# fp32 values for five groups of x, f16 key pairs from one fp32 transpose, and a new order of work in a two-layer graph attention kernel

## The diff under test

Values of x stay fp32 for groups 0 to 4 (before 0 to 2). Keys stay fp32 for group 0 alone. Groups 1 to 4 are transposed once in fp32; ScalarE copies the transpose to the f16 high part, and the vector engine subtracts that from the transpose for the low part. Squares of y move to ScalarE for groups 2 to 7 (before 4 to 6). The inputs are laid out in DRAM as one block for each group. SyncE's loads get a table of their own. All tables of order are new. The hooks named `warm` and the function `square_x` on ScalarE are there but their tables are empty.

```diff
-F32_GROUPS = 3
+F32_KEYS = (0,)
+F32_VALUES = (0, 1, 2, 3, 4)
...
-    split_x=[None, None, None, 7, 35, 39, 49, 59],
+    split_x=[None, None, None, None, None, 37, 52, 61],
...
-    split_yT=[72, 97, 123, 123, 126, 133, 153, 178],
-    split_yv=[72, 101, 115, 126, 126, 162, 210, 213],
-    square_y=[None, None, None, None, 142, 180, 198, None],
+    split_yT=[-45, -42, 76, 123, 124, 145, 163, 172],
+    split_yv=[83, 91, 96, 120, 188, 188, 200, 267],
+    square_y=[None, None, 122, 124, 134, 142, 150, 164],
...
-    low_x=[None, None, None, -3, 24, 31, 43, 52],
+    low_keys=[None, -15, -12, 5, 12, None, None, None],
+    low_x=[None, None, None, None, None, 22, 29, 44],
...
-    sum_y=[58, 70, 81, 88, None, None, None, 204],
-    max_y=[111, 111, 120, 123, 132, 197, 197, 222],
+    sum_y=[62, 83, None, None, None, None, None, None],
+    max_y=[97, 115, 124, 129, 132, 135, 150, 165],
...
-    inv_y=[158, 174, 176, 228, 246, 261, 287, 287],
+    inv_y=[83, 149, 163, 180, 237, 238, 274, 279],
...
+DMA_AT = dict(
+    x=[None, 34, 36, 62, 62, 62, 73, 90],
+    adj=[115, 116, 140, 146, 178, 181, 190, 197],
+    w=[-37],
+    y=[183, 213, 239, 240, 280, 283, 283, 299],
+    yT=[72, 99, 159, 207, 215, 246, 282, 295],
+)
...
-            load_x(1)
-            load_x(2)
-            load_adj(0)
-            load_x(3)
-            load_adj(1)
-            for g in range(4, NG):
-                load_x(g)
-                load_adj(g - 2)
...
+            def load_y(g):
+
+                if fp32_values(g):
                     sp.wait_ge(products_done, last_with[g] + 1)
                 else:
                     sp.wait_ge(*split_low(g))
                 sp.wait_ge(x_ss, g + 1)
-                sp.dma_start(rows[:, group(g), 0:D], y_keys[:, group(g), :]).then_inc(y_in[g], 16)
+                sp.dma_start(rows[:, group(g), 0:D], y_keys[g]).then_inc(y_in[g], 16)
...
             def copy_keys(g):
                 act.wait_ge(x_turned, g + 1)
-                if g < NF:
-                    nc.scalar.activation(keys32[:, g, :], T[g % 2][:, :], ACT.Copy).then_inc(x_keys_ready, 1)
+                if fp32_keys(g):
+                    nc.scalar.activation(keys32[:, k32.index(g), :], T[g % 2][:, :], ACT.Copy).then_inc(
+                        x_keys_ready, 1)
+                elif mixed(g):
+                    nc.scalar.activation(keys[0][:, 0, kcols(g)], T[g % 2][:, :], ACT.Copy).then_inc(x_keys_ready, 1)
                 else:
                     nc.scalar.activation(keys[0][:, :, kcols(g)], turned(g % 2), ACT.Copy).then_inc(x_keys_ready, 1)
...
+            def low_keys(g):
+                dve.wait_ge(x_turned, g + 1)
+                dve.wait_ge(x_keys_ready, g + 1)
+                nc.vector.tensor_tensor(keys[0][:, 1, kcols(g)], T[g % 2][:, :], keys[0][:, 0, kcols(g)],
+                                        ALU.subtract).then_inc(x_keys_low, 1)
...
-    two_layers(nc, dram("x_keys", [P, N // P, D]), dram("x_own", [P, Q // P, D]), dram("y_keys", [P, N // P, D]),
+    two_layers(nc, dram("x_keys", [G, P, T, D]), dram("x_own", [P, T, D]), dram("y_keys", [G, P, T, D]),
-               dram("yT", [D, N]), dram("adjT", [P, N // P, Q]), dram("WT", [D, D]), dram("bias", [D]), dram("b", [1]),
+               dram("yT", [G, D, Q]), dram("adjT", [G, P, T, Q]), dram("WT", [D, D]), dram("bias", [D]), dram("b", [1]),
```

More of the change, by code:

```diff
@@ L36 @@
 SPLIT_FROM = (12, 20)
-F32_GROUPS = 3
 F32_STEPS = (16, 17, 20, 31)
-TENSOR_AT = dict(
[L45 to L50, removed]
+F32_KEYS = (0,)
+F32_VALUES = (0, 1, 2, 3, 4)
+WARM = 4
+WARM_FIRST = 0
+WARM_SECOND = 0
+TENSOR_AT = dict(
+    warm=[],
+    turn_keys=[None, -6, 4, 25, 35, 61, 65, 78],
+    turn_att=[108, 141],
+    project=[110, 142],
+    turn_q1=[127, 160],
+    products=[38, 40, 62, 62, 69, 79, 84, 89, 93, 99, 100, 115, 120, 122, 127, 135, 157, 163, 175, 184, 195,
+        207, 215, 217, 231, 234, 262, 262, 262, 275, 275, 296],
@@ L51 @@
 )
 SCALAR_AT = dict(
-    rectify_x=[None, None, -1, None, None, None, None, None],
-    split_x=[None, None, None, 7, 35, 39, 49, 59],
[L56 to L59, removed]
+    square_x=[None, None, None, None, None, None, None, None],
+    rectify_x=[None, None, -8, None, None, None, None, None],
+    split_x=[None, None, None, None, None, 37, 52, 61],
@@ L60 @@
+    copy_q0=[-45],
+    split_q0=[-57],
+    copy_keys=[None, -38, 7, 23, 34, 48, 60, 64],
+    exps=[9, 16, 27, 39, 41, 41, 52, 61, 70, 74, 80, 94, 102, 106, 116, 122, None, None, None, None, None, None,
         None, None, None, None, None, None, None, None, None, None],
-    split_yT=[72, 97, 123, 123, 126, 133, 153, 178],
-    split_yv=[72, 101, 115, 126, 126, 162, 210, 213],
-    square_y=[None, None, None, None, 142, 180, 198, None],
-    copy_att=[100, 128],
+    split_yT=[-45, -42, 76, 123, 124, 145, 163, 172],
@@ L65 @@
+    split_yv=[83, 91, 96, 120, 188, 188, 200, 267],
+    square_y=[None, None, 122, 124, 134, 142, 150, 164],
+    copy_att=[101, 131],
     copy_att_T=[102, 135],
-    split_q1=[123, 155],
-    values_0=[-59],
+    split_q1=[122, 159],
+    values_0=[-63],
 )
 VECTOR_AT = dict(
[L71 to L75, removed]
@@ L85 @@
[L85 to L97, removed]
+    low_keys=[None, -15, -12, 5, 12, None, None, None],
+    low_yT=[48, 89, 125, 125, 128, 143, 175, 181],
+    low_yv=[82, 86, 95, 124, 196, 208, 235, 245],
+    low_q0=[-25],
+    stats_x=[None, -70, -70, -57, -51, -36, -13, 9],
@@ new lines @@
+    mean_x=[None, -69, -68, -50, -25, -15, 5, 20],
+    var_x=[-70, -68, -58, -32, -14, -1, 6, 26],
+    norm_x=[None, -58, -55, -12, -1, 4, 25, 38],
+    square_x=[None, -41, -3, 10, 24, 28, 38, 54],
+    low_x=[None, None, None, None, None, 22, 29, 44],
+    scale_x=[-24, -5, 4, 22, 28, 40, 53, 71],
+    sum_y=[62, 83, None, None, None, None, None, None],
+    max_y=[97, 115, 124, 129, 132, 135, 150, 165],
+    low=[None, None, None, None, None, None, None, None, 72, 79, 82, None, None, 111, 117, 122, None, None, 150,
+        167, None, 177, 186, 198, 198, 220, 220, 229, 229, 244, 244, None],
@@ L98 @@
+    sum_1=[90, 127],
+    residual=[96, 131],
+    stats_1=[98, 131],
+    mean_1=[101, 131],
+    square_1=[107, 135],
+    max_1=[111, 135],
+    make_q1=[117, 138],
+    low_q1=[121, 146],
+    half_1=[129, 276],
+    base_1=[135, 300],
+    centre_1=[101, 132],
+    var_1=[108, 133],
+    make_q0=[-63],
 )
 POOL_AT = dict(
-    rstd_x=[-46, -45, -45, -22, 26, 78, 80, 98],
-    inv_x=[-59, -5, 11, 28, 34, 90, 122, 147],
-    inv_y=[158, 174, 176, 228, 246, 261, 287, 287],
-    rstd_1=[212, 279],
@@ L105 @@
-    len_1=[169, 231],
+    rstd_x=[-59, -59, -47, -47, -30, -30, -8, 55],
+    inv_x=[-61, -37, -24, 11, 34, 68, 82, 83],
+    inv_y=[83, 149, 163, 180, 237, 238, 274, 279],
+    rstd_1=[173, 260],
+    len_1=[116, 219],
+)
[5 more added lines that the diff above has]
+    yT=[72, 99, 159, 207, 215, 246, 282, 295],
 )
@@ L113, in two_layers @@
 def two_layers(nc, x_keys, x_own, y_keys, yT, adjT, WT, bias, b, out):
-    NT, D = x_keys.shape[1], x_keys.shape[2]
+    D = x_keys.shape[3]
+    NT = x_keys.shape[0] * x_keys.shape[2]
     N = NT * P
-    Q = adjT.shape[2]
+    Q = adjT.shape[3]
     SUB = Q // P
@@ L125, in two_layers @@
     YSLOTS = 4
+    FREE = HALF * (D + 1)
     full = lambda layer, t: (layer, t, 2, 0, SUB)
@@ L132, in two_layers @@
     MID, MIDB = SPLIT_FROM
-    NF = F32_GROUPS
+    fp32_keys = lambda g: g in F32_KEYS
+    fp32_values = lambda g: g in F32_VALUES
+    k32 = [g for g in range(NG) if fp32_keys(g)]
+    k16 = [g for g in range(NG) if not fp32_keys(g)]
+    v16 = [g for g in range(NG) if not fp32_values(g)]
     steps = ([full(0, t) for t in range(0, MID, 2)]
@@ L147, in two_layers @@
     last_with = [max(i for i in range(NS) if steps[i][0] == 0 and steps[i][1] // GT == g) for g in range(NG)]
-    is32 = lambda i: i in F32_STEPS if steps[i][0] else steps[i][1] // GT < NF
+    is32 = lambda i: i in F32_STEPS if steps[i][0] else fp32_values(steps[i][1] // GT)
     by_act = lambda g: SCALAR_AT["rectify_x"][g] is not None
+    nz = lambda g: sum(not by_act(k) and fp32_values(k) for k in range(1, g + 1))
     nth = lambda g, first=0: sum(by_act(k) == by_act(g) for k in range(first, g + 1))
-    tables = (TENSOR_AT, SCALAR_AT, VECTOR_AT, POOL_AT)
+    tables = (TENSOR_AT, SCALAR_AT, VECTOR_AT, POOL_AT, DMA_AT)
     beats = [b for at in tables for when in at.values() for b in when if b is not None]
@@ L161, in two_layers @@
         adj = sb("adj", [P, NT, Q], F32)
-        keys32 = sb("keys32", [P, NF, GC], F32)
-        keys = [sb(f"keys{l}", [P, 2, N - (NF * GC if l == 0 else 0)], F16) for l in range(2)]
-        vals = [sb(f"vals{l}", [P, 2, NT - (NF * GT if l == 0 else 0), VC], F16) for l in range(2)]
+        keys32 = sb("keys32", [P, max(1, len(k32)), GC], F32)
+        keys = [sb("keys0", [P, 2, len(k16) * GC], F16), sb("keys1", [P, 2, N], F16)]
```

(107 more changed lines are left out.)

20 lines of the change are left out of this document (8 added, 12 removed).

## What the kernel has to compute

```python
def layer0(x, A_shape, W, bias, b):            # x here is relu(layernorm(x))
    y = jnp.linalg.norm(x, axis=-1, keepdims=True)
    A = x @ x.T / (y @ y.T) * b
    A = jnp.tanh(A / 8.0) * 8.0
    A = jnp.exp(A) * A_shape
    A = A / jnp.sum(A, axis=-1, keepdims=True)
    return (A @ x) @ W.T + bias

def layer1(x, y, adj):                         # x here is relu(layernorm(x))
    cos = _l2norm(x) @ _l2norm(y).T
    P = jax.nn.softmax(cos + (1.0 - adj) * NEG, axis=-1)
    return 0.5 * (P @ y) + 0.5 * x

x = x + layer0(relu(layernorm(x)), adj, W, bias, b)
x = x + layer1(relu(layernorm(x)), y, adj)     # x, y 4096x128, adj 4096x4096, fp32
```

## Where the time went without the edit

| what | value |
|---|---|
| time, median of 3 runs | 135.11 us (134.77 to 136.22) |
| profiled execution | 135.7 us, span of its slowest core 134.2 us |
| busy over the span | TensorE 82%, vector 86%, ScalarE 67%, GpSimd 29% |
| vector engine, 20 to 30 and 45 to 60 us | 10.00 of 10, 14.52 of 15 us |
| TensorE, 45 to 60 us | 14.90 of 15 us |
| f16 score matmul, 512 columns, start to start at 104 us | 0.21 to 0.22 us |
| fp32 products of one step; f16 products of one step | 2.00 us; 24 matmuls 0.06 us apart |
| squares of one y group on ScalarE | four of 335 ns and four reads of 226 ns, 0.29 us apart |
| DMA issue to landing, x groups and adjacency groups | 11.4 and 14.1 us |

### Profiler output for the unedited kernel

The page is one execution under the profiler, slowest core; times in us unless marked ns, Lnnn a source line. Parts: engine busy times, 40 slices in busy tenths (PEclk is TensorE's granted clock), DMA queues, the critical chain, the costliest instruction groups (busy, mean ns, idle before and its releaser), DMA issues.

```text
span 134.2 us, 3478 instructions; the slowest of 8 cores (129.9 to 134.2 us)
## 1 busy us (share of the span) xinstructions
PE 109.9 (82%) x1062; PEld 90.0 (67%) x1062; DVE 115.6 (86%) x353; ACT 89.5 (67%) x191; POOL 39.0 (29%) x42
## 2 busy tenths in 40 slices
PE   0143979899399999999893998999999929999990
PEld 0122343476389998999692996989999514778980
DVE  0757699997999899999999699999999947879953
ACT  2115179999489999999899378967988145335100
POOL 4051474653163311000007660070000990500000
PEclk9999999999869999999999599999999995999999
DMA  3788999992393096890022008100000000000002
GB/s 85 179 245 241 327 349 297 339 359 107 77 272 125 19 269 217 220 295 8 0 76 88 2 6 189 46 0 5 0 0 7 0 0 0 5 0 0 5 0 81
DMA packets 10966, 15.23 MB, mean 114 GB/s; under 512 B 579, under 2 KB 8900, under 8 KB 9924
## 3 DMA queue, kind: packets, MB, share of 16 engines
q1 hardware_dynamic: 10512, 14.62, 36.1%
q10 hardware_dynamic: 436, 0.39, 0.8%
HBM read 14.75 MB, written 0.26 MB: 112 GB/s over the span
## 4 chain that ended last, share of the span: by engine, by line
PE 36%; DVE 21%; issue 17%; DMA 8%; ACT 8%; POOL 4%; SPq 1%; DVEq 1%; ACTq 0%; POOLq 0%
DMA rows<-x_keys 8%; PE S L375 5%; PE S L377 5%; PE S L376 5%; PE O L410 5%; PE O L412 5%; PE O L414 5%; DVE wts_lo L722 4%; POOL key_scale L903 4%; PE O L405 3%; ACT wts L510 3%; DVE squares L647 3%; DVE wts L715 2%; DVE squares_y L685 2%; DVE rows L615 2%
## 5 line engine op out<-in xcount | busy, mean ns | idle before, releaser
L715 DVE TENSOR_TENSOR wts<-adj,wts 128x1024 f32<-128x1024 f32 x32 | 38.8, 1217 | 4.1 <-ACT wts L517 4.0
L410 PE MATMUL O<-vals,wts 128*128 128x129 f16 x176 | 32.3, 227 | 2.3 <-DVE wts_lo L722 2.3
L517 ACT ACTIVATE wts<-S,key_scale 128x256 f32<-128x256 f32 (+1 forms) x52 | 23.1, 538 | 14.4 <-PE O L414 7.1
L412 PE MATMUL O<-vals,wts 128*128 128x128 f16 x176 | 32.2, 224 | 0.0
L414 PE MATMUL O<-vals,wts_lo 128*128 128x129 f16 x176 | 32.1, 225 | 0.0
L375 PE MATMUL S<-q_T,keys 128*128 128x256 f16 (+1 forms) x92 | 27.4, 298 | 3.0 <-ACT wts L517 2.9
L377 PE MATMUL S<-q_T,keys 128*128 128x256 f16 (+1 forms) x92 | 27.4, 298 | 0.0
L376 PE MATMUL S<-q_T,keys 128*128 128x256 f16 (+1 forms) x92 | 27.4, 298 | 0.0
L722 DVE TENSOR_TENSOR wts_lo<-wts 128x1024 f16<-128x1024 f32 x22 | 26.5, 1218 | 0.0
L903 POOL TENSOR_TENSOR key_scale<-sq_len,neg_half 128x4 f32<-128x4 f32 x8 | 14.4, 1803 | 40.7 <-DVE sq_len L692 40.7
L510 ACT ACTIVATE wts<-S,key_scale 128x256 f32<-128x256 f32 (+1 forms) x52 | 23.3, 532 | 0.6 <-PE S L377 0.6
(11 more groups left out here) (84 smaller groups left out, 139.1 us busy)
## 6 DMA issues: line engine op xcount, KB each, us to landing
adj<-adjT SPq DMA_DIRECT2D x8, 1024.0 KB, 14.1
rows<-y_keys SPq DMA_DIRECT2D x8, 256.0 KB, 3.9
y_T<-yT SPq DMA_DIRECT2D x8, 256.0 KB, 4.2
rows<-x_keys SPq DMA_DIRECT2D x7, 256.0 KB, 11.4
out<-x_res ACTq DMA_DIRECT2D x2, 128.0 KB, 1.7
x_res<-x_own SPq DMA_DIRECT2D x1, 128.0 KB, 2.6
x_res<-x_own ACTq DMA_DIRECT2D x1, 128.0 KB, 2.8
w_T<-WT SPq DMA_DIRECT2D x1, 64.0 KB, 11.5
```

The costliest lines, as they stand in the source:

```text
L410: nc.tensor.matmul(o, hi[:, c], v[:, 0, 0:D + 1], start=first and j == 0 and u % HALF == 0, stop=False, skip_group_check=True)
L412: nc.tensor.matmul(o[:, 0:D], hi[:, c], v[:, 1, 0:D], start=False, stop=False, skip_group_check=True)
L517: last = nc.scalar.activation(e[:, c], S[i % 2][:, c], ACT.Exp, scale=key_scale[1][:, t0 + j:t0 + j + 1])
L715: nc.vector.tensor_tensor(w, adj[:, t0:t0 + n, u0 * P:(u0 + un) * P], w, ALU.mult).then_inc(wts_ready, 1)
```

## A guess before measuring

The first layer was taken as bounded by vector engine and TensorE together, so savings count only where both lose time. 135.1 - 3.5 (first layer) - 2.5 (second-layer root wait) = 129.1 us, range 125.5 to 132.5.

## Measured

Faster: a run takes 6.2% less time than it did.

The kernel takes 127.34 us (126.28 to 128.68), before 135.17 on the same chip; the ratio is 0.938, with a 95% interval from 0.928 to 0.949. The profiled execution has a slowest core of 124.6 us. In one profile further down, that of the new work in the old order placed a second time, one die ran at a lower clock than the other, and its marks are those of cores 0 to 3.

A forecast was written before the change was run, and what follows sets the result against it.

The forecast's parts named there:

- this wait: Second layer: scores waited for GpSimd's 5.00 us root, TensorE stood 2.7 us; earlier squares and maxima give back about 2.5 us.
- forecast 3.5: First layer: smaller TensorE gaps near 34 and 71 us together with the vector engine cut save above 3.5 us.
- the vector work taken out: First layer, vector engine: low parts and y squares leave, low-key subtractions and rectifying passes come; net about 4.5 us less.
- the vector gaps filled at the start: Before 17 us: with all x loaded ahead of the adjacency, statistics fill the vector engine's gaps; no separate size.
- TensorE's own work: First layer: f16 keys save 2.4 us, fp32 products of groups 3 and 4 cost 2.0; almost nothing net.
- The risk named for the other side: Queued y loads and six ScalarE square passes, about 1.2 us each, ahead of exponentials: 7 us would give 136.5 us.

The follow-up runs named there:

- the new work in the old order placed a second time: Kernel before with new split of work, old order and loads, early maximum, low-key passes right behind ScalarE's copies (beats -16, -1, 16, 30): 134.00 us against 135.78.

## Review

### Why the prediction was right in the sum and not in its parts

The forecast was 129.1 us, 6.0 less than before; measured are 127.3, 7.8 less. The direction and the range held. Its terms did so unequally.

**The main cause, the largest that one run shows by itself, is one wait in the second layer, with the low clock behind it: 3.8 of 8.5 us.** (The 8.5 us are the gain between marks in the traces, 7.8 that of the device times.) GpSimd's root of one group of y took 5.00 us and ended at 109 us. ScalarE's exponentials needed it and stood 4.6 us; TensorE stood 2.9 us behind them, on every core, and then ran with a granted clock of 0.83 over 110 to 120 us, that is partly at 1.2 GHz in place of 2.4. With one entry moved in the kernel before, so that this group's maximum comes earlier, it took 131.4 us against 135.45: 4.1 us from no work saved at all. Seven kernels with that maximum early took 44.7 to 45.5 us from the end of the first layer to the end, the new one 45.5 among them; the two that had it late, with nothing to fill TensorE's wait, took 49.3 and 49.7. The new kernel with this maximum put back late was not run.

The forecast had named this wait, read it as 2.7 us and put 2.5 us on it; the stage gave 3.8. **The step that failed is the size of the term: it counted the gap and not the slow stretch behind it.** With dummy matmuls through the waits at 71 and 108 us, which left ScalarE's 4.6 us wait for the root as it was, the clock was 1.00 on six of the eight cores of the profiled execution and the kernel took 132.9 us against 135.45; in the second layer that gave 2.0 us. The cores of the kernel before say the same of the gap of 2.3 us at 71 us: six cores ran at a mean clock of 0.91 in the stage around it and took 18.0 to 18.1 us, two ran at 1.00 and took 16.7 and 16.8. The Trainium skill ("TensorE: Matmul & The Clock Gate", "What's actually happening") says that a gate passes part of the clock pulses by how busy the array has lately been. The traces agree in kind: behind both gaps core 1 was granted 0.83, and 1.00 where they were filled; but the same gap of 2.3 us lowered the clock on some cores and not on others.

The root itself took 5.00 us beside a stream of vector passes over 128x1024, and the next one took 1.00 us while the vector engine stood idle for most of it. The Trainium skill ("SBUF — State Buffer", "SBUF: two separate sides") says that GpSimd shares a port pair with the vector engine, and that whichever of the two starts first holds it for a whole instruction. No run here separates this from other causes, and a busy vector engine alone does not set the time: with the early maximum that next root took 1.00 us again, with the vector engine busy for 10.00 of 10 us around it. The move did not make the root much faster (4.73 us), and the small root behind it went from 0.69 to 3.99 us; the move only put the slow ones where nobody waited.

**The first layer gained 4.7 us, forecast 3.5, and the likeness of the two is in part luck.** The forecast put its 3.5 us on the vector work taken out (4.5 us; the busy time fell by 4.3) and the vector gaps filled at the start, with no condition on the order. It had no term for the clock, and the runs show that neither part pays by itself:

- The new work in the old order, with the passes close behind their copies and the early maximum as well, took 134.0 us against 135.78, while that maximum alone had given 4.1. Its first half of the first layer ended at 65.3 us, before at 62.0. From 17 to 57 us TensorE is busy for only 33.5 us in the old order with this work, 36.9 in the kernel before, 38.7 in the new one.
- The old work in the new order took 134.9 us, and 138.7 with other places for the passes that only it has. In both the vector engine still stood behind ScalarE (4.3 and 8.3 us), so they are no measure of the best that the old work can do there.
- The new kernel with adjacency loads between the x loads took 133.8 us, about 6 us more. The forecast's step, that with all x loaded first the statistics fill the vector engine's gaps at the start, held in kind: the vector engine was busy for 15.3 of the first 20 us, before 13.5 (mean of eight cores). It did not say that the new order depends on it: statistics of groups up to 6 stand ahead of the first mask, and wait in program order for their loads. The first mask itself is 2.1 us later than before (24.6 against 22.5 us). The Trainium skill ("PSUM — Partial Sum Buffer", "Engine vs sequencer instructions") calls the queues of ScalarE, the vector engine and GpSimd strictly first in, first out. The trace agrees: with the loads mixed the vector engine stood 7.3 us for x groups, and its first mask came at 32.1 us.

So the 3.1 us of the first half were won only with work, order and loads together, and the runs don't divide them. The other 1.6 us (second half of the queries, 17.7 to 16.1) have two causes. With full clock the kernel before needs 16.7 to 16.8 us there, so about 1.0 us of the mean is the low clock behind the gap at 71 us; the dummies through that gap gave the same 1.1. Only 0.6 us are left for work and order. In the new order, though, the old work took 17.8 us with full clock on all eight cores, and the new work 16.1.

**TensorE's own work** was to stay equal. Its busy time fell from 109.9 to 104.2 us; the clock lost by that core before is, as an estimate, (1 - 0.962) x 134.2 = 5.1 us, which leaves 0.6 us. This step held.

**The risk named for the other side did not come true.** Six square passes on ScalarE were to stand ahead of exponentials. They are on the chain that ends last with 4% of the span, but the second layer took 45.5 us with them and 44.7 in the old kernel with the early maximum, where three passes were on ScalarE: 0.8 us apart. The y loads did queue: SyncE stood 17.5 us before one of them for the last product of its group. But ScalarE waited only 2.2 us for rows of y, and TensorE's waits between 56 and 86 us, 3.5 us in all, were for the attention output, the queries of the second layer and one group of keys. These waits are what is left there.

The block layout in DRAM was not run by itself. DMA packets went from 10966 to 10965, and an adjacency group lands 13.9 us after issue in place of 14.1, so the trace shows nothing of it.

### What to carry to other kernels

Look at every hole in TensorE's slices for the last thing that released it, and ask whether that thing could simply start earlier; then add to the hole what the granted clock loses behind it, here 2.0 us of 4.6. Compare cores of one execution with and without the low clock: that gives its price without a new run. Passes that two engines hand each other (copy here, subtraction there) belong right behind each other in both programs, and a new pass in a fixed order can cost more by its place than by its length: four passes of 2.7 us together, placed late, held TensorE for 11.8 us. Where work, order and loads are changed together, don't credit the work: try the smallest change of order in the old kernel first.

### What the runs showed that was not expected

- A hole of 2.3 us on TensorE cost 1.3 us more in low clock on six of eight cores and nothing on two, one of 2.9 us cost 2.0 us more, and 20 to 24 matmuls of zeros kept the clock up.
- A reciprocal root over 128x4 values on GpSimd took 1.00 us or 4.7 to 5.0 us, by when it ran, and one over 128x2 values 0.69 or 3.99 us.
- The same work with four passes of 0.67 us in three sets of places took 149.4, 137.1 and 134.0 us (the last two with the early maximum).
